# An attention and feed-forward layer on one core: preparation moved into the first batch's steps, the norms computed from PSUM without copies, and the order of the steps replaced

### Which function is being tuned?

```python
mod = (silu(c) @ wmod)                    # 6 factors of 128 for each batch
sa, ca, ga, sb, cb, gb = ...              # ga, gb kept at |.| >= 0.25
h = layernorm(x) * (1 + ca) + sa
ckv = h @ W_DKV; k = ckv @ W_UK; v = ckv @ W_UV; q = h @ W_UQ   # 16 heads of 8, causal, T = 512
x = x + ga * (softmax(q k^T / sqrt(8)) v) @ W_O
h = layernorm(x) * (1 + cb) + sb
for l in range(2):                        # local attention, 8 heads of 64, windows of 64
    s = shift_token(h)                    # the second 64 features come from the token before
    q, k, v = split(s @ wqkv[l]); q, k = rotary(l2norm(q) * qs[l], l2norm(k) * ks[l])
    h = h + local_attention(q, k, v) @ wo[l]
    s = shift_token(h)
    n = (s - mean(s)) / sqrt(var(s) + 1e-5) * ln_g[l] + ln_b[l]
    a, g = split(n @ w1[l] + b1[l]); h = h + (a * gelu(g)) @ w2[l] + b2[l]
x = x + gb * h
```

### What was edited?

The first block is gone. Its loads are issued at the head of SyncE's queue in the order in which they are needed, in 33 issues with a semaphore for each group, x of the first batch second, and its work is put into the steps of batch 0, in buffers of its own (`prep`). The norms no longer copy the centred product: for the first two, VectorE multiplies it from PSUM by the factor and by 1/sqrt in one instruction. The summand of the first norm (`sa`) is no longer added to y; its product with Wq, Wk and Wv, `added`, goes in as a bias. The summand of the second is added on ScalarE, VectorE and GpSimd. For the two norms of the feed-forward part the centring is folded into `W1`, so y is the shifted h times 1/sqrt; the `center` matmul stays there for the square. ScalarE's table for Gelu is asked for at the start of the `hid` step. `PLACES`, `TURNS` (but for SyncE's) and `FIRST_BANKS` have new contents, not shown.

```diff
@@ -103,31 +104,31 @@
 PARTS = {
     "PE": "center ctx down final hid join kheads load max out proj pturn qheads qkv rows1 score spread turn v values wctx wout wscore".split(),
     "ACT": "center ctx down hid join kheads load norm proj qheads qkv rows1 scale score spread v values wctx wexp wout".split(),
-    "DVE": "down final hid max out proj pturn rotate scale share turn wout wscore".split(),
-    "POOL": "keep norm proj rotate share values".split(),
+    "DVE": "center down final hid keep load max out proj pturn rotate scale share turn values wout wscore".split(),
+    "POOL": "keep norm proj rotate scale share values".split(),
     "SP": "final load proj rows1 wscore".split(),
 }
...
                     if kind == "load":
                         bank, full = banks.take(pe, (b, "xT"), [xt_r.at(b, 1)])
                         pe.wait_ge(*x_in.at(b, 16))
+                        if b == 0:
+                            pe.wait_ge(ld_const, 16)
+                            pe.wait_ge(zeroed, BANKS // 2)
+                            pe.wait_ge(filled, 2 + 2 * S2)
                         transposes(bank, lambda t: xn[s][:, t, :]).then_inc(full, 1)
+                        if b == 0:
+                            bank, full = banks.take(pe, "narrow", [(prep_act, 3)])
+                            pe.wait_ge(ld_kv, 16 * 4)
+                            pe.wait_ge(ld_cond, 16 * 2)
+                            pe.transpose(bank[0:32, 0:P], dkv, ident)
+                            pe.transpose(bank[:, P:P + B], cnat, ident[0:B, 0:B]).then_inc(full, 1)
                     elif kind == "center":
...
-                        bank, full = banks.take(pe, (b, "xc", n), [sq_r[n].at(b, max(n, 1))])
+                        bank, full = banks.take(pe, (b, "xc", n), [sq_r[n].at(b, max(n, 1))] + [y_r[n].at(b, 1)] * (n < 2))
                         src = xT1[s] if n == 0 else (xT if n == 1 else hs)[s][:, :]
                         pe.matmul(bank, centre, src, start=True, stop=True).then_inc(full, 1)
+                        if b == 0 and n == 0:
+                            bank, full = banks.take(pe, "factors", [(prep_act, 5), (prep_dve, 5)], 2)
+                            pe.wait_ge(prep_act, 1)
+                            pe.matmul(bank[:, 0:P], dkvT, uk, start=True, stop=True)
+                            pe.matmul(bank[:, P:2 * P], dkvT, uv, start=True, stop=True)
+                            pe.wait_ge(prep_dve, 4)
+                            for j in range(6):
+                                mm = pe.matmul(bank[:, T + j * B:T + (j + 1) * B], wm[:, j * P:(j + 1) * P], csil, start=True, stop=True)
+                            mm.then_inc(full, 1)
...
+                        if b == 0 and n == 0:
+                            bank, full = banks.take(pe, "added", [(prep_act, 6)])
+                            pe.wait_ge(prep_act, 5)
+                            pe.wait_ge(prep_dve, 6)
+                            for i, w in enumerate((Wq, Wk, Wv)):
+                                mm = pe.matmul(bank[:, i * B:(i + 1) * B], w[:, :], mod[:, 0, :], start=True, stop=True)
+                            mm.then_inc(full, 1)
                     elif kind == "proj":
...
+                        if b == 0 and g < DEPTH:
+                            bank, full = banks.take(pe, ("centred", g), [(prep_act, 8 + 2 * g)], 2)
+                            pe.wait_ge(prep_dve, 14 + g)
+                            for j in range(2):
+                                mm = pe.matmul(bank[:, j * T:j * T + HID], centre, W1[:, g, j * HID:(j + 1) * HID], start=True, stop=True)
+                            mm.then_inc(full, 1)
                     elif kind == "score":
...
+                        if b == 0:
+                            act.wait_ge(filled, 2 + 2 * S2)
+                            bank = banks.wait(act, "narrow")
+                            act.activation(dkvT, bank[0:32, 0:P], ACT.Copy).then_inc(prep_act, 1)
+                            act.activation(cT, bank[:, P:P + B], ACT.Copy).then_inc(prep_act, 1)
+                            act.activation(ce, bank[:, P:P + B], ACT.Exp, scale=-1.0).then_inc(prep_act, 1)
                     elif kind == "center":
                         n, = a
                         bank = banks.wait(act, (b, "xc", n))
-                        act.activation(y[s][:, :] if n else y1[s], bank, ACT.Copy).then_inc(xc_r[n][s], 1)
                         act.activation((sq if n else sq1)[s], bank, ACT.Square).then_inc(sq_r[n][s], 1)
+                        if b == 0 and n == 0:
+                            bank = banks.wait(act, "factors")
+                            act.activation(Wk[:, :].rearrange("p (r d q) -> p r d q", r=2, d=D1),
+                                           bank[:, 0:P].rearrange("p (q r d) -> p r d q", r=2, d=D1), ACT.Copy).then_inc(prep_act, 1)
+                            act.activation(Wv[:, :], bank[:, P:2 * P], ACT.Copy).then_inc(prep_act, 1)
                     elif kind == "spread":
                         n, = a
                         dst = (rs if n else rs1)[s]
...
+                        if b == 0 and n == 0:
+                            act.activation(added[:, :, :].rearrange("p i b -> p (i b)"), banks.wait(act, "added")[:, 0:3 * B],
+                                           ACT.Copy).then_inc(prep_act, 1)
                     elif kind == "proj":
                         i, = a
-                        act.activation(parts[s][3 * i], banks.wait(act, (b, "qk", i)), ACT.Copy).then_inc(hi_r[s], 1)
+                        bank = banks.wait(act, (b, "qk", i))
+                        if b < S2:
+                            act.wait_ge(prep_act, 6)
+                        act.activation(parts[s][3 * i], bank, ACT.Identity, bias=added[:, i, b:b + 1]).then_inc(hi_r[s], 1)
                     elif kind == "values":
                         src = banks.wait(act, (b, "v")).rearrange("p (t h d) -> p t h d", t=NT, h=H1)
...
-                        act.activation(y[s][:, :], banks.wait(act, (b, "join")), ACT.Copy).then_inc(ct_r[s], 1)
+                        act.activation(y[s][:, :], banks.wait(act, (b, "join")), ACT.Identity,
+                                       bias=added[:, 2, b:b + 1]).then_inc(ct_r[s], 1)
...
+                        if c == 0:
+                            act.preload_act_table_set(GELU)
+                            if b < S2:
+                                act.wait_ge(prep_dve, 13)
...
                     if shift is not None:
                         if shift == 0:
-                            act.wait_ge(*ym_r.at(b, 2))
+                            act.wait_ge(*y_r[1].at(b, 1))
+                            act.activation(hs[s][0:D2, :], y[s][0:D2, :], ACT.Identity,
+                                           bias=mod[0:D2, 3, b:b + 1]).then_inc(hsa_r[s], 1)
                         else:
                             act.wait_ge(*hres_r.at(b, shift))
-                        act.activation(hs[s][0:D2, :], hT[s][0:D2, :], ACT.Copy).then_inc(hsa_r[s], 1)
+                            act.activation(hs[s][0:D2, :], hT[s][0:D2, :], ACT.Copy).then_inc(hsa_r[s], 1)
 
...
+                        dve.tensor_tensor(csil, cT, cr, ALU.mult).then_inc(prep_dve, 1)
+                    elif kind == "center" and b == 0 and a[0] == 0:
+                        bank = banks.wait(dve, "factors")
+                        dve.tensor_copy(mod[:, :, :].rearrange("p j b -> p (j b)"), bank[:, T:T + 6 * B]).then_inc(prep_dve, 1)
+                        dve.wait_ge(prep_dve, 5)
+                        dve.tensor_scalar(mod[:, 1::3, :], mod[:, 1::3, :], 1.0, None, ALU.add).then_inc(prep_dve, 1)
+                    elif kind == "keep" and b == 0:
+                        dve.wait_ge(ld_late, 16 * LATE)
+                        for l in range(DEPTH):
+                            for j in range(2):
+                                sc = scl[:, l, j, :].unsqueeze(1).broadcast_to([P, NT, D2])
+                                dve.tensor_tensor(rot[:, l, 0, :, j, :], rot_raw[:, :, 2 * j, :], sc, ALU.mult).then_inc(prep_rot, 1)
+                                for half in range(2):
...
+                        for l in range(DEPTH):
+                            dve.tensor_scalar(W1[:, l, :], W1[:, l, :], lgb[:, l, 0:1], None, ALU.mult).then_inc(prep_dve, 1)
+                    elif kind == "scale":
                         n, = a
                         dve.wait_ge(*rs_r[n].at(b, 2 * max(n, 1)))
-                        dve.wait_ge(*xc_r[n].at(b, max(n, 1)))
-                        src = y[s][:, :] if n else y1[s]
-                        dve.tensor_tensor(src, src, (rs if n else rs1)[s], ALU.mult).then_inc(y_r[n][s], 1)
                         if n < 2:
-                            dve.wait_ge(*y_r[n].at(b, max(n, 1)))
-                            if n == 1 and b >= S2:
-                                dve.wait_ge(*stored.at(b, 0))
```

(142 more changed lines are left out.)

206 lines of the change are left out of this document (47 added, 159 removed), and 16 rows, old and new, of the table PLACES.

### Where does the old version spend its time?

The page is one execution under the profiler, slowest core; times in us unless marked ns, Lnnn a source line. Parts: engine busy times, 40 slices in busy tenths (PEclk is TensorE's granted clock), DMA queues, the critical chain, the costliest instruction groups (busy, mean ns, idle before and its releaser), DMA issues.

```text
span 2325.0 us, 55552 instructions
## 1 busy us (share of the span) xinstructions
PE 2014.4 (87%) x22090; PEld 1121.9 (48%) x22090; DVE 1537.0 (66%) x2425; ACT 1621.1 (70%) x4007; POOL 819.2 (35%) x764
## 2 busy tenths in 40 slices
PE   3499889798998989899798998989899898989966
PEld 2245545445454544545455454545545454454534
DVE  2476676666867666676666677676667766667643
ACT  2277848677686867868586785868678586776844
POOL 1024505235251533525144251524425152352422
PEclk9699989999999999999999999999999999999988
DMA  3300120302011020201202020020202003020100
GB/s 109 60 2 17 45 31 22 54 18 53 7 44 32 22 54 18 53 7 40 36 17 54 22 45 15 22 54 18 54 16 49 18 17 54 18 49 7 33 5 21
DMA packets 63259, 76.19 MB, mean 33 GB/s; under 512 B 10778, under 2 KB 58004, under 8 KB 60948
## 3 DMA queue, kind: packets, MB, share of 16 engines
q1 hardware_dynamic: 63004, 72.64, 14.9%
HBM read 9.17 MB, written 4.19 MB: 6 GB/s over the span
## 4 chain that ended last, share of the span: by engine, by line
PE 46%; ACT 19%; SPq 14%; DVE 10%; issue 4%; DMA 3%; POOL 2%; DVEq 0%; POOLq 0%; ACTq 0%
SPq L1064 12%; PE ps L530 7%; PE ps L620 5%; ACT pr L827 4%; PE ps L709 4%; PE ps L645 4%; ACT pr L789 4%; PE ps L646 3%; DMA K<-Kf 3%; PE ps L655 3%; PE ps L549 3%; PE ps L718 3%; PE ps L727 2%; PE ps L545 2%; ACT pr L800 2%
## 5 line engine op out<-in xcount | busy, mean ns | idle before, releaser
L1027 POOL TENSOR_TENSOR pr<-pr 128x1024 f32<-128x1024 f32 x128 | 302.5, 2363 | 635.5 <-DVE pr L937 635.5
L895 DVE TENSOR_REDUCE nm<-ps 128x2 f32<-128x256 f32 (+2 forms) x384 | 316.4, 861 | 139.0 <-PE ps L549 136.7
L1044 POOL TENSOR_TENSOR pr<-pr,shares 128x512 f32<-128x512 f32 x192 | 200.8, 1049 | 425.7 <-DVE shares L969 425.7
L827 ACT ACTIVATE pr<-ps,wb,inv 128x128 f32<-128x128 f32 x768 | 340.9, 469 | 13.5 <-DVE wb L954 13.3
L789 ACT ACTIVATE pr<-ps 128x1024 f32<-128x1024 f32 x320 | 312.1, 1030 | 26.5 <-PE ps L549 20.7
L545 PE MATMUL ps<-cb 64*64 64x256 bf16 (+1 forms) x2560 | 180.5, 271 | 132.7 <-DMA K<-Kf 103.8
L530 PE MATMUL ps<-cf,pr 128*128 128x128 f32 x1792 | 266.5, 281 | 25.1 <-POOL pr L1037 9.6
L530 PEld LDWEIGHTS ps<-cf,pr 128*128 128x128 f32 x1792 | 204.5, 142 | 146.9 <-issue 89.0
L930 DVE TENSOR_TENSOR pr<-ps,rot 128x1024 f32<-128x1024 f32 x128 | 156.4, 1222 | 101.6 <-ACT pr L800 100.4
L545 PEld LDWEIGHTS ps<-cb 64*64 64x64 bf16 x2560 | 74.0, 106 | 295.3 <-issue 156.7
L800 ACT ACTIVATE pr<-ps 128x1024 f32<-128x1024 f32 x128 | 131.2, 1025 | 104.3 <-DVE scr L939 75.4
(11 more groups left out here) (150 smaller groups left out, 4100.7 us busy)
## 6 DMA issues: line engine op xcount, KB each, us to landing
pr<-V SPq DMA_DIRECT2D x32, 512.0 KB, 4.6
Q<-Kf SPq DMA_DIRECT2D x224, 64.0 KB
K<-Kf SPq DMA_DIRECT2D x224, 64.0 KB
pr<-V SPq DMA_DIRECT2D x32, 384.0 KB, 6.2
xn<-in_L_attn_x SPq DMA_DIRECT2D x16, 256.0 KB, 2.8
out<-hT SPq DMA_DIRECT2D x16, 256.0 KB, 2.2
Q<-mT SPq DMA_DIRECT2D x128, 4.0 KB
Wqkv<-in_L_ffn_wqkv SPq DMA_DIRECT2D x1, 1536.0 KB
```

The lines of the kernel that those rows point to most:

```text
L827: ins = act.activation(P2[s][2 * (p % 3) + r][:, o:o + P], bank[:, r * T + o:r * T + o + P], ACT.Exp, scale=inv[s][:, t, h:h + 1], bias=wb ...
L895: ins = dve.tensor_reduce(nm[s][:, qt, h:h + 2], src[:, :, o:o + (qt + 1) * P], AX_X, ALU.max, negate=True)
L1027: pool.tensor_tensor(t1[s][t % 3], t1[s][t % 3], t2[s], ALU.add).then_inc(sum_r[s], 1)
L1044: pool.tensor_tensor(part, part, share, ALU.mult).then_inc(part_r[s], 1)
```

### What were the times without the change?

| | before |
|---|---|
| time, median of three runs | 2326.05 us |
| the profiled execution | 2326.8 us, its span 2325.0 us |
| TensorE busy | 2014.4 us (87%) |
| ScalarE busy | 1621.1 us (70%) |
| VectorE busy | 1537.0 us (66%) |
| GpSimd busy | 819.2 us (35%) |
| chain that ended last | TensorE 46%, ScalarE 19%, SyncE's queue 14%, VectorE 10%, issue 4%, DMA 3% |
| ScalarE table loads | 32 for Gelu and 32 back to Exp and Ln, 1283 ns each |

### What was predicted before the run?

The prediction saw two limits: a start with TensorE idle, and a nearly full steady part where only its idle time can be won. 19 + 20 + 17 = 56 us gave 2270 us, range 2235 to 2300 us.

### Faster or slower?

Change in run time: -3.3%.

The kernel with the change takes 2249.36 us (median of four runs, 2245.56 to 2254.26), beside 2326.61 us for the kernel before: a ratio of 0.9668, with a 95% interval of 0.9646 to 0.969. That is 77 us less. The profiled execution took 2245.56 us, with a span of 2243.8 us.

A forecast was written before the change was run, and what follows sets the result against it.

The forecast's parts named there:

- The start, 19 us: Start of the kernel: x and first-norm weights load first, so batch 0's spreading DMAs begin 23 us earlier; net 19 us.
- 4 us given back to the work moved into batch 0: Batch 0: rotary tables and the centring of W1, moved there, give back some 4 us of the earlier start.
- The copies in the norms, 20 us: Norms, steady part: TensorE's 45 waits for the square, 31.8 us, each lose the copy's 0.60 us; some 20 us in all.
- The DMA wait, 17 of at most 29 us: Steady part: TensorE's 103.8 us wait for spreading DMAs shrinks as they start earlier; up to 29 us, 17 taken.
- 2 us of earlier issue per batch: First norm: copy gone, two VectorE instructions become one of estimated 0.8 us, so spreading starts 2 us earlier each batch.
- its strongest risk: Steady part: new order suits the chip worse, each step waiting 5 us longer per batch, giving 2345 us; slower: chance 0.05.
- The Gelu table, counted as nothing: ScalarE's Gelu table: the change to it was counted as bringing nothing.
- GpSimd's extra addition: GpSimd: the extra addition it takes on was counted as nothing.

### Why was the prediction right, and where it was wrong?

The prediction said 2270 us, from 19 us in the start, 20 us from shorter waits for the square in the norms, and 17 us from spreading DMAs that start earlier. The kernel takes 2249.36 us, inside the range of 2235 to 2300 us. The total is near, but its parts are not what the prediction held them for.

The main cause of the measured outcome is the new order of the steps with its PSUM banks. With the new start and the new norms but the old order, the kernel took 2344.24 us (ratio 1.0062); with the new order it takes 0.9668 of the time before. That is 92 us, more than the whole gain of 77 us, because the other two parts, in the old order, had lost 15 us in sum: a gain of 25 us from the new start was eaten by buffers moved in memory (31 us), and the norms added 8 us. The new order hides most of these losses, so part of the 92 us is their recovery. With the old norms in place of the new ones, the same exchange of the order gave 53 us (from 2336.34 to 2283.96 us). What the order alone would bring to the kernel before was not run.

What the order does: in each batch, 28 DMAs spread q and k over partitions, and TensorE's first product that needs them stood too early in its list, 13 steps of the other batches behind the projection; it now stands 23 steps behind. TensorE's wait for these DMAs fell from 103.8 us to 25.2 us, of which 21.8 us are the first batch. The wait had a second price. The granted clock fell from 1.00 to 0.50 of full speed in it, that is to 1.2 GHz, and stayed there for some microseconds of work. In the steady part it is 1.00 now in place of 0.97, and TensorE's busy time there fell by 23.5 us with as many matmuls, more than its idle time did (17.0 us). With the order and the wait of the old kernel left as they were, but unused matmuls put into the wait, the kernel took 2310.88 us in place of 2328.07 us, with the clock at 1.00; so at least this part of the wait's price is the clock. The Trainium skill tells of this in "TensorE: Matmul & The Clock Gate", section "Part 1: The HAM clock gate (the "warmup" mystery)": the chip sets TensorE's clock by how busy it has been of late; the traces here agree (0.50 after the wait, 1.00 where it is hidden). Of the order, the sequence of TensorE's steps, those of the other engines and the banks were not run apart, so it stays open how much belongs to each.

Point by point:

- **The start, 19 us: right in kind, perhaps a little small.** The prediction had the DMAs of batch 0 begin near 30 us, 23 us earlier, and 4 us given back to the work moved into batch 0. They began at 24.60 us, 28.6 us earlier, and nothing was given back: from there to the same point of batch 2 both kernels take 230.85 us. The new start alone, with the buffers aligned as before, took 2303.36 us beside 2328.67 us, 25 us less (18 to 31 us by the interval of the ratio, so 19 us is not ruled out).
- **The copies in the norms, 20 us: this step failed.** It took TensorE's wait for the square of the centred product, shorter by the copy's 0.60 us in each of 45 places (27 us, of which it took 20), as time of the kernel. The wait did shrink, from 31.8 us to 6.2 us. But in the old order the new norms brought nothing: 2344.24 us with them, 2336.34 us without. There, too, the wait for the square fell, from 31.8 us to 7.6 us, but the wait for the DMAs did not (147.9 us with the new norms and 145.9 us without), and 31.5 us went into a new wait for the PSUM bank in which the centred product now stays until VectorE has read it. Only in the new order, with its own banks, are they worth 30 us (ratio 0.9799 without them, 0.9668 with).
- **The DMA wait, 17 of at most 29 us: right place, wrong lever, too small.** The prediction wanted to gain here by 2 us of earlier issue per batch. VectorE's two instructions did become one of 0.75 us. But what hides the DMAs is more work of TensorE between issue and use: with the new order and the old norms only 0.8 us of that wait is left behind the first batch. The price of the clock was not in the sum at all. The prediction named the new order as what decides how much of this wait is used and as its strongest risk, but gave it no term of its own, and it is the largest gain. That the total came within 21 us is in part luck: terms that were too small or did not hold stood beside a gain and a loss that were not in the sum.
- **A loss that nobody saw.** A new buffer for the preparation moved the buffers of the spreading DMAs by 12704 bytes, 160 more than a multiple of 256. A move by 416 bytes, also 160 more than a multiple of 256, makes the kernel before 30 us slower (2359.04 us beside 2328.67 us, with no other edit), as each packet of 1024 bytes takes 0.107 us instead of 0.093 us. In the kernel after they take 0.106 us, but its order hides nearly all of that time. Whether the kernel after would be faster with aligned buffers was not run.
- **The Gelu table, counted as nothing: right.** ScalarE loads it 32 times at 1283 ns in both kernels. GpSimd's extra addition did no harm that shows.

In ratios to the kernel before: the start 0.9894; the moved buffers, with that start, 1.0029; the norms in the old order 1.0062; the new order 0.9668. In microseconds: -25, +31, +8, -92, which gives -78 against the 77 measured. The +8 is not clear of the scatter (the intervals 1.0003 to 1.0055 and 1.0029 to 1.0096 overlap).

### What carries over to other kernels?

Where an engine follows a fixed list, first count what stands in it between the issue of a transfer and its first use. A few independent steps moved in between can be worth more than a shorter path to the issue, and a part of the work saved elsewhere only counts once that wait is gone. A wait of TensorE of some 6 us, as here, costs its length and then the slower clock behind it. When a new buffer is put ahead of others, look at how far it moves the buffers of small frequent DMAs: here 416 bytes cost 30 us, and a move by a multiple of 1024 bytes did not bring the loss.

### What did the hardware show that was not expected?

- Spreading 1024-byte packets from SBUF to SBUF take 0.093 us each in the kernel before, and 0.107 us with the buffers moved by 416 bytes. The last ones then land late enough to stretch each batch from 136.8 us to 138.8 us. With the new start and the buffers moved by a multiple of 1024 bytes it was 0.098 us, not quite 0.093 us, with intervals of 137.7 us; that was the slowest of ten executions, and whether the rest is scatter stays open.
- The time from the last of these issues to the landing differs from batch to batch within one run: by the records of the packets, 1.4 to 7.7 us in the kernel before. Here are three batches of its chain (start us, us; each piece begins about 0.6 us before the last issue ends):

```profile
1118.66 9.03 DMA K<-Kf
1260.74 3.13 DMA K<-Kf
1395.86 4.01 DMA K<-Kf
```

- Unused matmuls in a wait made the kernel faster (2310.88 us beside 2328.07 us).
